# Recurrent cells written out by chunk, with the transpositions, the state update, the means and the squares of a chunk placed inside the next chunk

## The chip, the core and the metric

The kernel runs on one core of a Trainium2 chip. A time is the device time of one execution in microseconds (us); the kernel before took 1595.79 us as the median of three runs (1593.08 to 1596.27). The profile was taken on one more execution, which took 1590.89 us. Names of engines: PE is TensorE's matmul stream (PEld its weight loads), DVE is VectorE, ACT is ScalarE, POOL is GpSimd, SP is the engine that issues most DMAs. The granted clock (PEclk) is given as a share of full speed: 1.00 is 2.4 GHz and 0.50 is 1.2 GHz.

## What is computed

The input is a table `x` of 3327 rows of 128 values and an adjacency matrix of 3327 x 3327. A graph layer with three attention heads and two gated recurrent cells adds to `x`; then a transformer block (attention with 4 heads and a mixture of 8 experts, 2 chosen for each row) adds to the result. The change lies in the two recurrent cells and in what follows them directly:

```python
def _gru_cell(x, hstate, Wih, Whh, bih, bhh):
    gi = x @ Wih.T + bih
    gh = hstate @ Whh.T + bhh
    ir, iz, inn = jnp.split(gi, 3, axis=1)
    hr, hz, hn = jnp.split(gh, 3, axis=1)
    r = jax.nn.sigmoid(ir + hr)
    z = jax.nn.sigmoid(iz + hz)
    n = jnp.tanh(inn + r * hn)
    return (1.0 - z) * n + z * hstate
...
edge_output = _gru_cell(node_support, h, edge_Wih, edge_Whh, edge_bih, edge_bhh)
node_output = _gru_cell(edge_support, h, node_Wih, node_Whh, node_bih, node_bhh)
return de[:, None] * edge_output + dn[:, None] * node_output
...
x = x + _L0_gnn_ref(_layernorm(x, axis=-1), adj, adj, ...)
x = x + _L0_ffn_ref(_layernorm(x, axis=-1)[None], ...)[0]
```

Both diagonals `de` and `dn` are that of the same matrix. The mean and the sum of squares of each row of the new `x` are what the next layer norm needs.

## The kernel before

The 3327 rows are padded to 26 blocks of 128. The program is a sequence of stages, each a block of instruction streams, one per engine, with semaphores between them; a stage begins when the one ahead of it has ended on all engines. Each engine works through its stream in the order in which it is written. There is no scheduler: the order in the code is the order on the engine.

The stage of the change is `gru_program`. The rows stand in the free dimension there: `NS` and `E` hold the two cells' inputs (128 features on the partitions, all rows along the free dimension), `HT` (`HTR` in the code) the state, `OT` the sum of the two cells' outputs. The rows are worked through in seven chunks (`QCH`): six of four blocks (512 columns) and a last one of two blocks (256 columns). For each chunk c there are two cells, g = 0 (edge) and g = 1 (node).

- PE, `gates` (L1123 to L1133): six matmuls for each cell into four PSUM banks, 4g to 4g+3; banks 4g+2 and 4g+3 hold the two parts of the candidate. A matmul in 32 bit runs as two instructions.
- ACT, `act` (L1147 to L1159): two sigmoids of a cell (L1154), later its tanh (L1158).
- DVE, `cells` (L1175 to L1207): `u_pre` in two steps (L1181, L1184), then after the tanh the mixture in three or four (L1189, L1192, and L1196 for g = 0, L1202 and L1206 for g = 1).

A loop on each engine (`chunk_loop`, L1229) runs the six full chunks, and the last chunk stands behind it. Only after the loop and the last chunk come three further loops over the seven chunks, which the three engines run beside each other: PE transposes `OT` (L1140, one matmul with the identity for each block), DVE adds the transposed blocks times the diagonal to `X` and gets each row's sum from the same instruction (L1213), and then the negative mean (L1217); ACT squares the centred rows and sums them (L1165). PE's semaphores are `u_slot` (a PSUM bank of candidates is free), `u_o` (a cell of `OT` is done) and `u_x2` (a block of `X` is updated).

The stage behind it (`qkv_program`) begins with the square root of the sums of squares (L1338), so it needs the last chunk's squares.

Of the kernel before, what the change touches and what calls it, by code (L numbers as in the profile page):

```python
# [5 lines left out]
P = 128  # L6
N = 3327
NB = (N + P - 1) // P
NP = NB * P
C = 128  # L10
# [10 lines left out]
BANK = 512  # L21
# [28 lines left out]
QCH = [(4 * c, min(4, NB - 4 * c)) for c in range((NB + 3) // 4)]  # L50

ALU = mybir.AluOpType
ACT = mybir.ActivationFunctionType
# [5 lines left out]
ds = bass.ds  # L59
# [1037 lines left out]
def gru_program(nc, t, T):  # L1097

    NS, X, HTR, EST, OT = (T[k] for k in ("NS", "X", "HTR", "EST", "OT"))
    nk = len(QCH)  # L1100
    with ExitStack() as ctx:
        sem = lambda name: ctx.enter_context(nc.semaphore(name))
        tile = lambda name, shape: ctx.enter_context(nc.sbuf_tensor("u_" + name, shape, F32))
        ps = ctx.enter_context(nc.psum_tensor("u_ps", [P, 8, BANK], F32))
        wi, wh, bi, bh, brz = T["wi"], T["wh"], T["bi"], T["bh"], tile("brz", [P, 2, 3])
        rz, pre, cand, mix = (tile(n, [P, 2, 2 * BANK]) for n in ("rz", "pre", "cand", "mix"))
        s_in, s_brz, s_slot, s_mm, s_rz, s_pre, s_cand, s_mix, s_o, s_to, s_x2, s_gfree = map(
            sem, ("u_in", "u_brz", "u_slot", "u_mm", "u_rz", "u_pre", "u_cand",
                  "u_mix", "u_o", "u_to", "u_x2", "u_gfree"))
        s_mean = sem("u_mean")  # L1110
        s_gw = T["s_gw"]
        block = ctx.enter_context(nc.Block())

        @block.sync
        def _(sp):
            sp.dma_start(X, t["x"].rearrange("(b p) c -> p b c", p=P)).then_inc(s_in, 16)
            sp.wait_ge(s_in, 16)

        @block.tensor
        def _(pe):  # L1120
            pe.wait_ge(s_gw, 16 * 8)

            def gates(c0, c, w):  # L1123
                for g, src in enumerate((NS, EST)):
                    pe.wait_ge(s_slot, 2 * c + g + 1)
                    b = 4 * g
                    s, h = src[:, ds(c0, w)], HTR[:, ds(c0, w)]
                    for k in range(2):
                        pe.matmul(ps[:, b + k, 0:w], wi[:, g, k * C:(k + 1) * C], s, start=True, stop=False)
                        pe.matmul(ps[:, b + k, 0:w], wh[:, g, k * C:(k + 1) * C], h, start=False, stop=True)  # L1130
                    pe.matmul(ps[:, b + 2, 0:w], wi[:, g, 2 * C:3 * C], s, start=True, stop=True)
                    pe.matmul(ps[:, b + 3, 0:w], wh[:, g, 2 * C:3 * C], h, start=True,
                              stop=True).then_inc(s_mm, 1)  # L1133
            chunk_loop(pe, gates)
            for k, (b0, nb) in enumerate(QCH):
                pe.wait_ge(s_o, max(2 * nk - 1, 2 * k + 2))
                if k >= 2:
                    pe.wait_ge(s_x2, QCH[k - 2][0] + QCH[k - 2][1])
                for b in range(nb):
                    m = pe.transpose(ps[:, k % 2, b * P:(b + 1) * P], OT[:, (b0 + b) * P:(b0 + b + 1) * P],  # L1140
                                     T["eye"][:])
                m.then_inc(s_to, 1)

        @block.scalar
        def _(a):
            a.wait_ge(s_brz, 1)

            def act(c0, c, w):
                for g in range(2):
                    b = 4 * g  # L1150
                    a.wait_ge(s_mm, 2 * c + g + 1)
                    a.wait_ge(s_gfree, 2 * c + g + 1)
                    for k in range(2):
                        i = a.activation(rz[:, g, k * BANK:k * BANK + w], ps[:, b + k, 0:w], ACT.Sigmoid,  # L1154
                                         bias=brz[:, g, k:k + 1])
                    i.then_inc(s_rz, 1)
                    a.wait_ge(s_pre, 4 * c + 2 * g + 2)
                    a.activation(cand[:, g, 0:w], pre[:, g, 0:w], ACT.Tanh,  # L1158
                                 bias=bi[:, g, 2:3]).then_inc(s_cand, 1)  # L1159
            chunk_loop(a, act)  # L1160
            for k, (b0, nb) in enumerate(QCH):
                a.wait_ge(s_mean, k + 1)
                away = (mix, pre)[b0 // 16].rearrange("p g (b c) -> p (g b) c", c=C)
                for b in range(b0, b0 + nb):
                    a.activation(away[:, b % 16, :], X[:, b, :], ACT.Square,  # L1165
                                 bias=T["nmean"][:, b:b + 1], accum_out=T["spread"][:, b:b + 1])

        @block.vector
        def _(v):
            v.sem_inc(s_slot, 2)  # L1170
            v.sem_inc(s_gfree, 2)
            v.wait_ge(s_gw, 16 * 8)
            v.tensor_tensor(brz[:], bi[:], bh[:], ALU.add).then_inc(s_brz, 1)

            def cells(c0, c, w):  # L1175
                for g in range(2):
                    b = 4 * g
                    m = 2 * c + g
                    v.wait_ge(s_rz, m + 1)

                    v.scalar_tensor_tensor(pre[:, g, 0:w], ps[:, b + 3, 0:w], bh[:, g, 2:3],  # L1181
                                           rz[:, g, 0:w], ALU.add, ALU.mult).then_inc(s_pre, 1)
                    v.wait_ge(s_pre, 2 * m + 1)
                    v.tensor_tensor(pre[:, g, 0:w], pre[:, g, 0:w], ps[:, b + 2, 0:w],  # L1184
                                    ALU.add).then_inc(s_pre, 1)
                    v.wait_ge(s_pre, 2 * m + 2)
                    v.sem_inc(s_slot, 1)
                    v.wait_ge(s_cand, m + 1)
                    v.tensor_tensor(mix[:, g, 0:w], HTR[:, ds(c0, w)], cand[:, g, 0:w],  # L1189
                                    ALU.subtract).then_inc(s_mix, 1)  # L1190
                    v.wait_ge(s_mix, 3 * m + 1)
                    v.tensor_tensor(mix[:, g, 0:w], mix[:, g, 0:w], rz[:, g, BANK:BANK + w],  # L1192
                                    ALU.mult).then_inc(s_mix, 1)
                    v.wait_ge(s_mix, 3 * m + 2)
                    if g == 0:
                        v.tensor_tensor(OT[:, ds(c0, w)], mix[:, g, 0:w], cand[:, g, 0:w],  # L1196
                                        ALU.add).then_inc(s_mix, 1)
                        v.wait_ge(s_mix, 3 * m + 3)
                        v.sem_inc(s_o, 1)
                        v.sem_inc(s_gfree, 1)  # L1200
                    else:
                        v.tensor_tensor(mix[:, g, 0:w], mix[:, g, 0:w], cand[:, g, 0:w],  # L1202
                                        ALU.add).then_inc(s_mix, 1)
                        v.wait_ge(s_mix, 3 * m + 3)
                        v.sem_inc(s_gfree, 1)
                        v.tensor_tensor(OT[:, ds(c0, w)], OT[:, ds(c0, w)], mix[:, g, 0:w],  # L1206
                                        ALU.add).then_inc(s_o, 1)  # L1207
            chunk_loop(v, cells)
            v.wait_ge(s_in, 16)
            for k, (b0, nb) in enumerate(QCH):  # L1210
                v.wait_ge(s_to, k + 1)
                for b in range(b0, b0 + nb):
                    v.scalar_tensor_tensor(X[:, b, :], ps[:, k % 2, (b - b0) * P:(b - b0 + 1) * P],  # L1213
                                           T["dcol"][:, b:b + 1], X[:, b, :], ALU.mult, ALU.add,
                                           accum_out=T["sums"][:, b:b + 1]).then_inc(s_x2, 1)
                v.wait_ge(s_x2, b0 + nb)
                v.tensor_scalar(T["nmean"][:, b0:b0 + nb], T["sums"][:, b0:b0 + nb], -1.0 / C, None,  # L1217
                                ALU.mult).then_inc(s_mean, 1)


def turned_to(engine, s_tr, s_out, ps, dst, scale):

    for k, (b0, nb) in enumerate(QCH):
        engine.wait_ge(s_tr, k + 1)
        engine.activation(dst[:, b0 * P:(b0 + nb) * P], ps[:, k % 2, 0:nb * P], ACT.Copy,
                          scale=scale).then_inc(s_out, 1)


def chunk_loop(engine, body):  # L1229

    full = NP // BANK
    with engine.Fori(0, full) as c:
        body(c * BANK, c, BANK)
    body(full * BANK, full, NP - full * BANK)


def stack_parts(sp, T, g):
# [900 lines left out]
def build(nc, t, out):  # L2138

    with ExitStack() as ctx:  # L2140
# [7 lines left out]
        with ExitStack() as graph:  # L2148
# [19 lines left out]
            with ExitStack() as c1:  # L2168
# [26 lines left out]
                with ExitStack() as c6:  # L2195
                    big = lambda name: c6.enter_context(nc.sbuf_tensor(name, [P, NP], F32))[:]
                    T["X"] = XR[:]
                    T["OT"] = big("OT")
                    gru_program(nc, t, T)
# [116 lines left out]
```

## Time and profile before

| what | value |
|---|---|
| median of three runs | 1595.79 us |
| profiled execution, device time | 1590.89 us |
| its span, first to last instruction | 1589.1 us |
| mean granted clock | 0.940 |
| stage of the cells: first matmul to last square | 776.1 to 864.8 us |
| its chunks, first matmul to last matmul | 776.1 to 846.1 us |
| its transpositions, updates and squares | 849.8 to 864.8 us |

The device time is 1.8 us longer than the span. The stage of the change takes 88.7 us of the span. The rest of the span runs other stages, ahead of it and behind it.

### The profile page before, as it was taken

How to read it: one execution, taken by the hardware profiler on the slowest of the kernel's cores; microseconds unless marked ns; L12 is line 12 of the kernel's file. 1: busy time of each engine (PE TensorE's matmuls, PEld its weight loads, DVE VectorE, ACT ScalarE, POOL GpSimd, SP SyncE). 2: the span in 40 equal slices, each digit the busy share in tenths (PEclk: the TensorE clock that was granted, in tenths of full speed). 3: DMA queues.
4: the chain of work that ended last, by engine and by line, in shares of the span. 5: the costliest groups of instructions: out<-in, count | busy, mean ns of one | idle time of the engine just before them, and what ended most of it. 6: DMA issues, size and time to landing. Idle time of an engine off the chain costs nothing. (4 is left out here: it accounts for less than half of the span.)

```text
span 1589.1 us, 23184 instructions
## 1 busy us (share of the span) xinstructions
PE 1410.3 (89%) x9608; PEld 714.3 (45%) x9608; DVE 1061.0 (67%) x1503; ACT 658.0 (41%) x578; POOL 101.3 (6%) x109
## 2 busy tenths in 40 slices
PE   4898996699999999999895687898989999899992
PEld 4343346544444444444343343333333333477771
DVE  5565653698888888887277868778686765035654
ACT  3000000576776777677255221343434544443330
POOL 0000000000000000000000000000000003600356
PEclk9899997899999999999996859999999999999996
DMA  4576740423222322310101235000000001111223
GB/s 165 185 254 195 252 139 1 178 86 116 100 86 91 124 86 86 114 58 0 46 0 54 80 75 178 2 2 2 2 1 2 2 1 57 48 54 54 78 85 101
DMA packets 58588, 128.70 MB, mean 81 GB/s; under 512 B 6853, under 2 KB 43757, under 8 KB 54765
## 3 DMA queue, kind: packets, MB, share of 16 engines
q1 hardware_dynamic: 55149, 120.31, 22.8%
q0 software_dynamic: 3328, 6.82, 1.4%
q8 instruction: 80, 1.31, 0.3%
q14 instruction: 31, 0.25, 0.1%
HBM read 109.52 MB, written 13.76 MB: 78 GB/s over the span
## 5 line engine op out<-in xcount | busy, mean ns | idle before, releaser
L659 PE MATMUL m_G<-room,m_hw 128*128 128x512 f32 (+1 forms) x1092 | 441.2, 563 | 6.3 <-DVE room L601 6.3
L659 PEld LDWEIGHTS m_G<-room,m_hw 128*128 128x128 f32 x1092 | 208.1, 191 | 241.3 <-issue 224.8
L1651 DVE TENSOR_REDUCE t_pm<-t_M 128x1 f32<-128x512 f32 (+3 forms) x392 | 232.2, 630 | 99.4 <-PE t_M L1483 62.7
L1608 ACT ACTIVATE t_pt<-t_S 128x2048 f32<-128x2048 f32 (+1 forms) x98 | 166.5, 1699 | 270.5 <-PE t_S L1540 174.0
L1483 PE MATMUL t_M<-KA,QA 96*32 96x512 bf16 (+3 forms) x1568 | 138.6, 376 | 30.0 <-DVE t_pm L1651 25.0
L313 PE MATMUL a_ps<-a_at,H 128*128 128x512 f32 (+1 forms) x364 | 157.9, 587 | 0.0
L601 DVE TENSOR_TENSOR room<-room 128x3328 f32<-128x3328 f32 x42 | 150.8, 3619 | 7.5 <-ACT room L629 4.8
L595 DVE TENSOR_SCALAR room<-NM,Ecol 128x3328 f32<-128x3328 f32 x52 | 101.6, 1953 | 63.3 <-PE m_G L659 62.8
L1483 PEld LDWEIGHTS t_M<-KA,QA 96*32 96x32 bf16 x1568 | 39.0, 96 | 167.2 <-DVE t_pm L1651 144.1
L631 ACT ACTIVATE room<-room 128x3328 f32<-128x3328 f32 x26 | 77.4, 2976 | 80.6 <-DVE room L595 80.6
L1532 PE MATMUL t_S<-Q,K 32*128 32x512 f32 (+3 forms) x880 | 105.9, 561 | 2.2 <-ACT t_pt L1608 1.2
L313 PEld LDWEIGHTS a_ps<-a_at,H 128*128 128x128 f32 x364 | 69.4, 197 | 83.7 <-issue 83.0
L1560 PE MATMUL t_O<-t_pt,V 128*32 128x512 f32 (+3 forms) x880 | 95.1, 517 | 0.6 <-ACT t_rec L1601 0.5
L1568 PE MATMUL t_D<-t_pt,ones 128*32 128x512 f32 (+3 forms) x880 | 94.5, 514 | 0.0
L634 ACT ACTIVATE room<-NM,EcolN 128x3328 f32<-128x3328 f32 x26 | 80.0, 3076 | 14.8 <-PE m_G L659 14.8
L629 ACT ACTIVATE room<-room 128x3328 f32<-128x3328 f32 x26 | 77.4, 2977 | 20.0 <-DVE room L595 20.0
L306 ACT COPY NS<-a_ps 128x1792 f32<-128x1792 f32 (+1 forms) x2 | 3.1, 1545 | 199.4 <-PEq L370 199.4
L1754 POOL DMA_INDIRECT xtable<-R,x_slot x52 | 50.5, 971 | 523.1 <-DVE x_slot L1848 507.9
L260 DVE TENSOR_SCALAR room<-a_at 128x1792 fp8e4<-128x1792 f32 (+1 forms) x52 | 53.4, 1026 | 37.0 <-DMA a_at<-in_adjT 36.1
L637 ACT ACTIVATE room<-room 128x3328 f32<-128x3328 f32 x26 | 77.4, 2978 | 0.8
L1957 DVE TENSOR_TENSOR e_hh<-e_sg,e_ps 128x341 f32<-128x341 f32 x66 | 33.7, 510 | 60.4 <-ACT e_sg L2024 51.0
L2024 ACT ACTIVATE e_sg<-e_ps 128x341 f32<-128x341 f32 x66 | 30.1, 456 | 89.8 <-PE e_ps L2094 89.7
(291 smaller groups left out, 1741.6 us busy)
## 6 DMA issues: line engine op xcount, KB each, us to landing
a_at<-in_adjT SPq DMA_DIRECT2D x26, 896.0 KB, 4.7
room<-in_adjT SPq DMA_DIRECT2D x14, 1664.0 KB, 6.6
a_at<-in_adjT SPq DMA_DIRECT2D x26, 768.0 KB, 4.3
XR<-in_adjT SPq DMA_DIRECT2D x6, 1664.0 KB, 7.1
H<-in_adjT SPq DMA_DIRECT2D x6, 1664.0 KB, 6.7
e_xt<-xtable SPq DMA_DIRECT2D x15, 256.0 KB, 3.0
ytable<-e_y SPq DMA_DIRECT2D x15, 256.0 KB, 2.4
q_cs<-in_rope SPq DMA_DIRECT2D x1, 3328.0 KB, 10.9
```

What stands on the lines that cost most here:

```text
L313: m = pe.matmul(ps[:, a:a + w], H[:, b.row, :], at[:, b.slot, a:a + w], start=b.start, stop=False, skip_group_check=True)
L595: v.tensor_scalar(ys[n % NY], NM[:, h, :], Ecol[:, b * EROWS + h:b * EROWS + h + 1], 0.0, ALU.add, ALU.min).then_inc(s_z, 1)
L601: v.tensor_tensor(ys[n % NY], ys[n % NY], slots[b % NA], ALU.mult).then_inc(s_w, 1)
L629: a.activation(ys[n % NY], ys[n % NY], ACT.Exp).then_inc(s_y, 1)
L634: a.activation(ys[(n + 2) % NY], NM[:, 2, :], ACT.Relu, scale=-1.0, bias=EcolN[:, b * EROWS + 2:b * EROWS + 3]).then_inc(s_relu, 1)
L659: m = pe.matmul(G[:, k, 0:w], hw[:, b % 2, h * C:(h + 1) * C], ys[n % NY][:, c0:c0 + w], start=(n == 0), stop=(n == HEADS * NB - 1), skip_ ...
L1483: m = pe.matmul(bank[r:r + HD, 0:w], QA[0:STACK, h, q + r:q + r + HD], KA[0:STACK, h // REP, kc * BANK:kc * BANK + w], start=True, stop=no ...
L1532: pe.matmul(S[:, h, j * w + col:(j + 1) * w], K32[r, kb * P:(kb + 1) * P], Q32[r, q0 + col:q0 + w], start=j == 0, stop=False, skip_group_c ...
L1560: pe.matmul(O[r, col:w], V[:, kb, g:g + HD], pt[:, n % 2, h, j * w + col:(j + 1) * w], start=n == first[c], stop=False, skip_group_check=T ...
L1568: m = pe.matmul(D[HD * h:HD * (h + 1), col:w], T["ones"][:, 0:HD], pt[:, n % 2, h, j * w + col:(j + 1) * w], start=n == first[c], stop=Fal ...
L1608: a.activation(pt[:, n % 2, :, col:w], S[:, :, col:w], ACT.Exp, scale=float(HD) ** -0.5).then_inc(s_e, 1)
L1651: v.tensor_reduce(pm[:, kc, h, s:s + 1], bank[:, 0:w], AX, ALU.max).then_inc(s_mr, 1)
```

## The change

The loop on each engine is written out, chunk by chunk. The transposition, the update with the mean, and the squares of chunk c-1 are moved from behind all chunks to a place inside chunk c:

- PE transposes chunk c-1 between the six matmuls of cell 0 and those of cell 1 of chunk c, into bank 7, and waits for `u_o` ahead of that. Bank 7 is also the last one that cell 1 writes, so that its last matmul waits for `u_x2`, the update's last block.
- DVE updates `X` and gets the means of chunk c-1 between cell 0 and cell 1 of chunk c.
- ACT squares the rows of chunk c-1 behind the tanh of cell 1 of chunk c, into a tile of its own (`away`).
- The last chunk's transposition (bank 0), update and squares stand behind everything.

```diff
+        away = tile("away", [P, NB, C])
...
-            def gates(c0, c, w):
+            def turn(k, bank):
+
+                b0, nb = QCH[k]
+                pe.wait_ge(s_o, 2 * k + 2)
+                for b in range(nb):
+                    m = pe.transpose(ps[:, bank, b * P:(b + 1) * P], OT[:, (b0 + b) * P:(b0 + b + 1) * P],
+                                     T["eye"][:])
+                m.then_inc(s_to, 1)
+
+            for c, (b0, nb) in enumerate(QCH):
+                c0, w = b0 * P, nb * P
                 for g, src in enumerate((NS, EST)):
                     pe.wait_ge(s_slot, 2 * c + g + 1)
                     b = 4 * g
-                    s, h = src[:, ds(c0, w)], HTR[:, ds(c0, w)]
+                    s, h = src[:, c0:c0 + w], HTR[:, c0:c0 + w]
+                    if g and c:
+                        turn(c - 1, b + 3)
...
                     pe.matmul(ps[:, b + 2, 0:w], wi[:, g, 2 * C:3 * C], s, start=True, stop=True)
+                    if g and c:
+                        pe.wait_ge(s_x2, b0)
                     pe.matmul(ps[:, b + 3, 0:w], wh[:, g, 2 * C:3 * C], h, start=True,
                               stop=True).then_inc(s_mm, 1)
-            chunk_loop(pe, gates)
-            for k, (b0, nb) in enumerate(QCH):
-                pe.wait_ge(s_o, max(2 * nk - 1, 2 * k + 2))
-                if k >= 2:
-                    pe.wait_ge(s_x2, QCH[k - 2][0] + QCH[k - 2][1])
...
+            pe.wait_ge(s_slot, 2 * nk)
+            turn(nk - 1, 0)
...
-            def act(c0, c, w):
+            def squares(k):
+
+                b0, nb = QCH[k]
+                a.wait_ge(s_mean, k + 1)
+                for b in range(b0, b0 + nb):
+                    a.activation(away[:, b, :], X[:, b, :], ACT.Square,
+                                 bias=T["nmean"][:, b:b + 1], accum_out=T["spread"][:, b:b + 1])
...
+                if c:
+                    squares(c - 1)
+            squares(nk - 1)
...
-            def cells(c0, c, w):
+            def updated(k, bank):
+
+                b0, nb = QCH[k]
+                v.wait_ge(s_to, k + 1)
+                for b in range(b0, b0 + nb):
+                    v.scalar_tensor_tensor(X[:, b, :], ps[:, bank, (b - b0) * P:(b - b0 + 1) * P],
+                                           T["dcol"][:, b:b + 1], X[:, b, :], ALU.mult, ALU.add,
+                                           accum_out=T["sums"][:, b:b + 1]).then_inc(s_x2, 1)
+                v.wait_ge(s_x2, b0 + nb)
+                v.tensor_scalar(T["nmean"][:, b0:b0 + nb], T["sums"][:, b0:b0 + nb], -1.0 / C, None,
+                                ALU.mult).then_inc(s_mean, 1)
+
+            for c, (first, some) in enumerate(QCH):
+                c0, w = first * P, some * P
                 for g in range(2):
+                    if g and c:
+                        if c == 1:
+                            v.wait_ge(s_in, 16)
+                        updated(c - 1, 7)
...
+            updated(nk - 1, 0)
```

On PE, this is the end of cell 0 and the whole of cell 1 in the loop before (`u_ps` is the PSUM tile, `u_wi` and `u_wh` are weights):

```order
L1132 MATMUL u_ps<-HT,u_wh 128x512
L1125 REGISTER_ALU
L1129 REGISTER_ALU [waits u_slot]
L1129 MATMUL u_ps<-E,u_wi 128x512
L1130 MATMUL u_ps<-HT,u_wh 128x512
L1129 MATMUL u_ps<-E,u_wi 128x512
L1130 MATMUL u_ps<-HT,u_wh 128x512
L1131 MATMUL u_ps<-E,u_wi 128x512
L1132 MATMUL u_ps<-HT,u_wh 128x512
```

And this is the same place of chunk 1 in the changed kernel:

```order
L1147 MATMUL u_ps<-HT,u_wh 128x512
L1129 MATMUL u_ps<-eye,OT 128x128 [waits u_o,u_slot]
L1129 MATMUL u_ps<-eye,OT 128x128 x3
L1142 MATMUL u_ps<-E,u_wi 128x512
L1143 MATMUL u_ps<-HT,u_wh 128x512
L1142 MATMUL u_ps<-E,u_wi 128x512
L1143 MATMUL u_ps<-HT,u_wh 128x512
L1144 MATMUL u_ps<-E,u_wi 128x512
L1147 MATMUL u_ps<-HT,u_wh 128x512 [waits u_x2]
```

Four transpositions with a wait for `u_o` stand between the cells, and the last matmul of cell 1 has a wait for `u_x2`.

On DVE, this is the end of cell 0 and the first instruction of cell 1 in the loop before:

```order
L1196 REGISTER_ALU [waits u_mix]
L1196 TENSOR_TENSOR OT<-u_mix,u_cand 128x512
L1198 REGISTER_ALU
L1179 REGISTER_ALU [waits u_mix]
L1181 SCALAR_TENSOR_TENSOR u_pre<-u_ps,u_bh,u_rz 128x512 [waits u_rz]
```

And this is the same place in chunk 2 of the changed kernel (`XR` is the tile of `X`):

```order
L1226 TENSOR_TENSOR OT<-u_mix,u_cand 128x512 [waits u_mix]
L1193 SCALAR_TENSOR_TENSOR XR,sums<-u_ps,dcol,XR 128x128 [waits u_mix,u_to]
L1193 SCALAR_TENSOR_TENSOR XR,sums<-u_ps,dcol,XR 128x128 x3
L1197 TENSOR_SCALAR nmean<-sums 128x4 [waits u_x2]
L1211 SCALAR_TENSOR_TENSOR u_pre<-u_ps,u_bh,u_rz 128x512 [waits u_rz]
```

The update of the chunk ahead stands between the two cells, and the loop's register instructions are gone.

On ACT, this is the start of the stage before, ahead of the first sigmoid:

```order
L1232 UNCONDITIONAL_BRANCH [waits u_brz]
L1232 ISA
L1154 ACT_TABLE_LOAD [waits u_gfree]
L1154 ACTIVATE u_rz<-u_ps,u_brz 128x512 [waits u_mm]
```

And this is the start of it in the changed kernel:

```order
L1152 UNCONDITIONAL_BRANCH
L1171 ACT_TABLE_LOAD [waits u_gfree,u_mm]
L1171 ACTIVATE u_rz<-u_ps,u_brz 128x512 [waits u_brz]
```

The load of the function table now stands behind the wait for the first matmuls; it is the only one in the stage, where before it stood in the loop's body.

## Rows read from the trace of the kernel before

**Rows 1.** The page, busy time of each engine over the span.

```profile
PE 1410.3 (89%) x9608; PEld 714.3 (45%) x9608; DVE 1061.0 (67%) x1503; ACT 658.0 (41%) x578; POOL 101.3 (6%) x109
```

**Rows 2.** Busy time by stretch (stretch, length, engines' busy us, PEclk, DMA share, GB/s).

```profile
776.00:780.50 4.50, 4.42 (x5) 1.85 (x6) 0.17 (x1) 1.28 (x1) 0.00 (x0) 0.50 0.66 178
788.70:840.20 51.50, 51.50 (x122) 22.81 (x121) 38.16 (x56) 26.28 (x35) 0.00 (x0) 1.00 0.00 0
849.80:864.80 15.00, 6.98 (x26) 4.72 (x26) 10.79 (x65) 10.62 (x53) 0.00 (x0) 0.50 0.00 0
```

**Rows 3.** Timeline of chunks 0 to 2 (start, us, what, [idle before, releaser]).

```profile
783.74 1.26 ACT L1154 ACTIVATE u_rz<-u_ps,u_brz 128x512 f32<-128x512 f32 x2 [5.92 <-PE u_ps L1132]
...
788.69 1.02 PE L1129 MATMUL u_ps<-NS,u_wi 128*128 x2
...
788.89 1.26 ACT L1154 ACTIVATE u_rz<-u_ps,u_brz 128x512 f32<-128x512 f32 x2 [1.62 <-PE u_ps L1132]
788.96 0.69 DVE L1196 TENSOR_TENSOR OT<-u_mix,u_cand 128x512 f32 x1
...
790.19 0.75 DVE L1181 SCALAR_TENSOR_TENSOR u_pre<-u_ps,u_bh,u_rz 128x512 f32<-128x512 f32 x1 [0.54 <-ACT u_rz L1154]
...
793.90 0.69 DVE L1202 TENSOR_TENSOR u_mix<-u_mix,u_cand 128x512 f32<-128x512 f32 x1
...
794.74 0.69 DVE L1206 TENSOR_TENSOR OT<-OT,u_mix 128x512 f32 x1
...
795.35 0.74 DVE L1181 SCALAR_TENSOR_TENSOR u_pre<-u_ps,u_bh,u_rz 128x512 f32<-128x512 f32 x1
...
798.13 1.02 PE L1132 MATMUL u_ps<-HT,u_wh 128*128 x2
...
799.19 1.26 ACT L1154 ACTIVATE u_rz<-u_ps,u_brz 128x512 f32<-128x512 f32 x2 [1.62 <-PE u_ps L1132]
```

**Rows 4.** Timeline of the last chunk, the transpositions, the updates and the squares.

```profile
846.85 0.48 DVE L1181 SCALAR_TENSOR_TENSOR u_pre<-u_ps,u_bh,u_rz 128x256 f32<-128x256 f32 x1
...
848.23 0.82 ACT L1154 ACTIVATE u_rz<-u_ps,u_brz 128x256 f32<-128x256 f32 x2
...
849.27 0.42 DVE L1196 TENSOR_TENSOR OT<-u_mix,u_cand 128x256 f32<-128x256 f32 x1
...
849.81 1.97 PE L1140 MATMUL u_ps<-eye,OT 128*128 128x128 f32 x8 [3.68 <-DVEq L1199]
849.94 0.48 DVE L1181 SCALAR_TENSOR_TENSOR u_pre<-u_ps,u_bh,u_rz 128x256 f32<-128x256 f32 x1 [0.25 <-DVE OT L1196]
...
852.94 0.43 DVE L1206 TENSOR_TENSOR OT<-OT,u_mix 128x256 f32<-128x256 f32 x1
853.29 0.35 DVE L1213 SCALAR_TENSOR_TENSOR XR<-u_ps,dcol,XR 128x128 f32<-128x128 f32 x1
...
854.60 1.09 PE L1140 MATMUL u_ps<-eye,OT 128*128 128x128 f32 x4 [2.82 <-DVE XR L1213]
854.69 0.40 ACT L1165 ACTIVATE u_mix<-XR,nmean 128x128 f32<-128x128 f32 x1 [3.27 <-DVE nmean L1217]
...
859.73 0.66 PE L1140 MATMUL u_ps<-eye,OT 128*128 128x128 f32 x2 [0.20 <-DVE XR L1213]
...
864.61 0.19 ACT L1165 ACTIVATION_READ_ACCUMULATOR u_pre<-XR,nmean 128x1 f32 x1
```

**Rows 5.** Timeline on ACT, a table load inside the loop and the sigmoids behind it.

```profile
792.43 1.28 ACT L1154 ACT_TABLE_LOAD   x1
794.04 1.27 ACT L1154 ACTIVATE u_rz<-u_ps,u_brz 128x512 f32<-128x512 f32 x2 [0.32 <-PE u_ps L1132]
```

**Rows 6.** Busy time by stretch in later stages where PE stops and goes.

```profile
923.00:954.00 31.00, 24.67 (x269) 8.89 (x272) 18.48 (x36) 5.46 (x5) 0.95 (x1) 0.56 0.42 101
954.00:985.00 31.00, 24.35 (x440) 9.44 (x432) 25.06 (x49) 7.04 (x7) 0.00 (x0) 0.99 0.71 222
1075.00:1095.00 20.00, 16.02 (x224) 6.56 (x220) 16.37 (x35) 3.48 (x4) 0.00 (x0) 0.91 0.01 2
```

More of the change, by code:

```diff
@@ L1131, in gates @@
                     pe.matmul(ps[:, b + 2, 0:w], wi[:, g, 2 * C:3 * C], s, start=True, stop=True)
+                    if g and c:
+                        pe.wait_ge(s_x2, b0)
                     pe.matmul(ps[:, b + 3, 0:w], wh[:, g, 2 * C:3 * C], h, start=True,
                               stop=True).then_inc(s_mm, 1)
-            chunk_loop(pe, gates)
-            for k, (b0, nb) in enumerate(QCH):
-                pe.wait_ge(s_o, max(2 * nk - 1, 2 * k + 2))
-                if k >= 2:
-                    pe.wait_ge(s_x2, QCH[k - 2][0] + QCH[k - 2][1])
[L1139 to L1142, printed above, removed]
+            pe.wait_ge(s_slot, 2 * nk)
+            turn(nk - 1, 0)
         @block.scalar
@@ L1146, in _ @@
             a.wait_ge(s_brz, 1)
-            def act(c0, c, w):
+            def squares(k):
[4 more added lines that the diff above has]
+                                 bias=T["nmean"][:, b:b + 1], accum_out=T["spread"][:, b:b + 1])
+            for c, (b0, nb) in enumerate(QCH):
+                w = nb * P
                 for g in range(2):
@@ L1159, in act @@
                                  bias=bi[:, g, 2:3]).then_inc(s_cand, 1)
[L1160 to L1166, printed above, removed]
+                if c:
+                    squares(c - 1)
+            squares(nk - 1)
         @block.vector
@@ L1207, in cells @@
                                         ALU.add).then_inc(s_o, 1)
[L1208 to L1218, printed above, removed]
+            updated(nk - 1, 0)
 def turned_to(engine, s_tr, s_out, ps, dst, scale):
@@ L1226, in turned_to @@
                           scale=scale).then_inc(s_out, 1)
[L1229 to L1234, printed above, removed]
 def stack_parts(sp, T, g):
```

## The prediction

> **What bounds the kernel now.** I read the page's busy times first: PE is busy 89% of the span [rows 1], but that mean says nothing of one stage. So I took busy times by stretch over the cells [rows 2]. From 788.7 to 840.2 PE is busy for all of the 51.5 us at full clock, while DVE has 38.16 and ACT 26.28: in the chunks PE is the bound, and the period of a chunk, from the node cell's sigmoids of one chunk to those of the next, is 799.19 - 788.89 = 10.30 us [rows 3]. That is 24 matmul instructions of 0.429 us, 12 for a cell, 5.15 us. Behind the chunks, from 849.8 to 864.8, PE runs 6.98 us at half clock, DVE 10.79, ACT 10.62 [rows 2]: a tail in which no engine is full, ended by ACT's last square at 864.61 + 0.19 = 864.80 [rows 4]. The change spends PE's fully used chunks in order to shorten that tail. Third I read the timeline, for who waits for whom and how long each handoff takes.
>
> **The period of a chunk after the change.** Nothing is computed that was not computed before; what is new is two waits in PE's stream, and PE works in order. I follow one turn of the ring that they close, from the node cell's sigmoids of chunk c-1 to those of chunk c, for four-block chunks:
>
> - sigmoids to DVE's first step: 790.19 - 788.89 = 1.30;
> - that step to the node cell's last write of OT: 794.74 - 790.19 = 4.55;
> - OT to the edge cell's first step in chunk c: 795.35 - 794.74 = 0.61;
> - edge cell, first step to its write of OT: written out, it has the handoffs of the node cell up to its third mixture step, 793.90 - 790.19 = 3.71 (all [rows 3]);
> - that write to the update: 849.94 - 849.27 = 0.67 for a 0.42 us write, so 0.25 behind its end; with the 0.69 us of a 512-column write 0.94 [rows 3, 4];
> - update's start to PE released: 854.60 - 853.29 = 1.31 [rows 4];
> - PE's last matmul to the next sigmoids: 799.19 - 798.13 = 1.06 [rows 3].
>
> The sum is 13.48 us: 3.18 more than PE's 10.30. The ring holds because both ends are waits of PE: the last matmul of the node cell waits for the update, the update stands behind the whole edge cell of chunk c on DVE, that behind the node cell of chunk c-1, and that waits for the matmuls ahead. Before, DVE's work of a chunk lay beside PE's; now it lies in a row with it.
>
> PE meets both waits. It reaches the transposition when the edge cell's matmuls are issued, 788.69 + 5.15 - 788.89 = 4.95 after the sigmoids; OT is done at 1.30 + 4.55 + 0.69 = 6.54, and PE starts 0.12 later (849.27 + 0.42 to 849.81 [rows 4]), at 6.66. So the first wait costs PE 1.71 us, with the node cell's six matmuls and the next chunk queued behind it, and ACT waiting for those. Four transpositions hold PE 4 x 0.22 = 0.88 at half clock (eight took 1.97, four 1.09 [rows 4]), so 0.44 at full clock. Five matmuls more (4.29) bring it to 11.39, and the update releases it at 1.30 + 4.55 + 0.61 + 3.71 + 0.94 + 1.31 = 12.42: a second wait of 1.03. ACT's four squares, 4 x 0.40 [rows 4], stand behind the tanh and end about when the next sigmoids are due; I count nothing for them, and 0.1 a chunk if they are late.
>
> Five turns of the ring lie between chunk 0 and chunk 5: 5 x 3.18 = **+15.9**.
>
> **The first chunk.** The table load of 1.28 us [rows 5] stood ahead of the first matmuls' wait and now stands behind it, so the first sigmoids, at 783.74 before, come 1.28 later. PE does not feel that, but DVE does: OT of the edge cell moves from 788.96 to 790.24, the node cell's first step to 0.94 behind that, 791.18 for 790.19 [rows 3]: **+1.0**. Bounds: 0 if the handoffs are shorter, 1.3 at most. The Trainium skill (ScalarE: Activation LUTs, What ACT_TABLE_LOAD costs) puts a drain of about 1.38 us behind a load, which would make this some 2.4 us, an estimate from that page. The trace does not agree: the load that began at 792.43 was followed by sigmoids at 794.04, 1.61 us later, of which 0.32 went to a wait for PE [rows 5].
>
> **The tail.** Before, chunk 5's node sigmoids began at 788.89 + 5 x 10.30 = 840.39, and the stage ended 24.41 us later. After, from the same point: 5.85 to the write of OT, 0.61 + 2.42 (846.85 to 849.27) for the edge cell with 256 columns, 0.67 to the update, 1.31 to PE, 1.06 - 0.43 = 0.63 for the narrower last matmul, 0.86 for sigmoids (0.82) and handoff, 3.00 (849.94 to 852.94), 0.43 + 0.12 to PE, 0.66 for two transpositions (859.73). The update of four blocks with the mean took 1.40 to the first square (853.29 to 854.69); for two I take 0.9, and 0.9 for two squares (0.40 each and the read). The sum is 18.36 (all [rows 4], 5.85 from [rows 3]): -6.05. But PE is out of work there from about 2.4, when the edge cell's half-width matmuls are through, to 6.66, 4.3 us; after 3.68 us of idling the clock stood at 0.50 [rows 2, 4]. At half clock the transpositions take 0.88 and five matmuls 4.29, to 11.83, where the update allows 10.86, and the last one 0.43 more: +1.4. So the tail gives **-4.65**, between -6.05 and -4.65.
>
> **The clock inside the chunks.** PE will be busy (10.30 + 0.44) / 13.48 = 80% of a period, in pieces. Three stretches with 79 to 80% of busy PE stood at 0.56, 0.99 and 0.91 [rows 6], so the share alone does not decide. I take the middle one: 0.91 means 18% of the time at half clock, 2.4 us of a period, 1.2 us of work lost, of which the second wait swallows 1.03: 0.2 x 5 = **+1.0**. Bounds: 0 at 0.99; the other end is the rival below. The Trainium skill (TensorE: Matmul & The Clock Gate, A second HAM failure mode: psum-queue depth-cycling) says that short waits between groups of matmuls, as PSUM banks are cycled, can make the clock swing to and fro; by that rule the rival below comes true, at its price. The trace agrees in the first of the three stretches and not in the second.
>
> Gone are the loops' branches, which cost PE nothing (its period is all matmuls [rows 2]), and the table load in the loop's body, which hides behind PE [rows 5]. The written-out code is longer; the trace has no wait for code to price that by, and I take 0.
>
> **Sum:** 15.9 + 1.0 - 4.65 + 1.0 = +13.2 us. On the profiled execution, 1590.89, that is 1604.1; this execution was 4.9 us below the median of the runs, so on 1595.79 I expect **1609.0 us**.
>
> **Rivals.**
> - The clock falls at the wait of every chunk. The spell of half clock at the stage's start took 4.5 us of busy PE [rows 2], which loses 2.25 us of work; less 1.03 of wait that is 1.2 a chunk, 6.1 in all: 15.9 + 1.0 - 4.65 + 6.1 = +18.4, **1614.2**. For it: 0.56 in the first stretch of [rows 6]; against: a wait of 1.71 us is less than half of the 3.68 after which the clock was seen low.
> - Only the first wait binds, and the update is through before PE asks. Then a period is 6.66 + 0.44 + 5.15 + 0.20 = 12.45, +2.15: 5 x 2.15 + 1.0 - 6.05 = +5.7, **1601.5**. Against it stands DVE's order, which puts the edge cell ahead of the update.
> - The other side, not slower: PE meets neither wait and stays the bound. A period is then 10.30 + 0.44, the table load is hidden, and 5 x 0.44 - 6.05 = -3.9 gives **1591.9**. It decides from a ring of 10.74 or less, 2.74 under my 13.48. For it: DVE and ACT have idle time in the chunks; against: that idle time is handoffs of a chain, not room.
>
> **Chances.** Forecast 0.64; the falling clock 0.22; one wait only 0.07; not slower 0.05; the rest, 0.02, is something unseen. A measurement of this kernel can tell about 0.2%, 3.2 us, from no change. The forecast's own range is 1605 to 1612 (squares late, the tail's clock, the runs' spread of 3 us). With most of the falling clock and part of the third case the range is 1602 to 1617. Faster by over 0.2%: 0.04; within: 0.04; slower: 0.92.
>
> **What would show it.** In the changed profile: four transpositions in each chunk with about 1.7 us of idle PE ahead, released by DVE's write of OT; about 1 us ahead of the last matmul of the node cell, released by the update; sigmoids of the node cell 13.5 us apart; the first table load behind the first matmuls; a tail of about 20 us from chunk 5's node sigmoids. I am wrong if the period stays near 10.7, if PE's idle time sits elsewhere, or if PEclk in the chunks is well under 0.9.

## The result and the profile after

The changed kernel takes 1602.01 us (median of 20 runs, 1597.03 to 1611.84) and the kernel before 1593.97 us beside it (20 runs, 1589.81 to 1601.57). The ratio is 1.0057, 95% interval 1.0045 to 1.0069: 9.1 us slower (7.2 to 11.0). The profiled execution of the changed kernel took 1601.75 us at a mean clock of 0.943, with 0.940 before. So the sign is that of the forecast. The time, 1609.0, is 7 us off: the median lies below the forecast's own range of 1605 to 1612, and only just inside the wide one of 1602 to 1617. By the time alone the second rival (one wait only, 1601.5) is nearest; it is the profile that tells the two apart.

The page of the changed kernel, the span and the busy time of each engine:

```profile
span 1599.8 us, 23005 instructions
PE 1410.0 (88%) x9608; PEld 712.1 (45%) x9608; DVE 1062.6 (66%) x1503; ACT 651.9 (41%) x573; POOL 101.0 (6%) x109
```

The line answers to [rows 1]. PE did 9608 instructions in 1410.0 us, before 9608 in 1410.3, in a span that is 10.7 us longer. No work was added. What came is time in which PE has nothing to do.

Where it came is seen in one turn, from the node cell's sigmoids of one chunk to those of the next, on the three engines of the changed kernel (start, us, what, [idle time before it, releaser]). Such a period is called a turn below; the function `turn` in the code, which transposes a chunk, is something else. The rows answer to [rows 3]:

```profile
805.07 1.27 ACT L1171 ACTIVATE u_rz<-u_ps,u_brz 128x512 f32<-128x512 f32 x2 [5.52 <-PE u_ps L1147]
806.36 0.75 DVE L1211 SCALAR_TENSOR_TENSOR u_pre<-u_ps,u_bh,u_rz 128x512 f32<-128x512 f32 x1 [2.95 <-ACT u_rz L1171]
...
810.92 0.69 DVE L1236 TENSOR_TENSOR OT<-OT,u_mix 128x512 f32<-128x512 f32 x1
...
811.53 0.74 DVE L1211 SCALAR_TENSOR_TENSOR u_pre<-u_ps,u_bh,u_rz 128x512 f32<-128x512 f32 x1
811.76 0.63 PE L1129 MATMUL u_ps<-eye,OT 128*128 128x128 f32 x4 [1.58 <-DVE OT L1236]
...
815.23 0.69 DVE L1226 TENSOR_TENSOR OT<-u_mix,u_cand 128x512 f32<-128x512 f32 x1
816.17 0.35 DVE L1193 SCALAR_TENSOR_TENSOR XR<-u_ps,dcol,XR 128x128 f32<-128x128 f32 x1 [0.25 <-DVE OT L1226]
817.40 1.12 PE L1147 MATMUL u_ps<-HT,u_wh 128*128 128x512 f32 x2 [0.72 <-DVE XR L1193]
818.56 0.69 ACT L1171 ACTIVATE u_rz<-u_ps,u_brz 128x512 f32<-128x512 f32 x1 [4.81 <-PE u_ps L1147]
```

The reader is to see the ring: sigmoids at 805.07, DVE's first step at 806.36, the node cell's write of OT at 810.92, the edge cell from 811.53 to its write of OT at 815.23, the update at 816.17, PE's last matmul at 817.40, and sigmoids again at 818.56, 13.49 us later. PE stands idle twice in it, 1.58 us ahead of the transposition (released by DVE's write of OT) and 0.72 us ahead of the last matmul (released by the update of `X`). Before, PE was busy for the whole of such a stretch [rows 2]. The two waits and 0.44 us of transpositions make 2.74 of the 3.19 us that a turn has grown by; the rest lies at the edges of the waits, as two instructions that take 1.02 us begin every 0.86 us as long as PE has work, and that overlap is lost there.

The first chunk of the changed kernel, on ACT, DVE and PE:

```profile
784.92 1.28 ACT L1171 ACT_TABLE_LOAD   x1 [12.44 <-PE u_ps L1147]
786.21 1.27 ACT L1171 ACTIVATE u_rz<-u_ps,u_brz 128x512 f32<-128x512 f32 x2
...
790.03 1.27 ACT L1171 ACTIVATE u_rz<-u_ps,u_brz 128x512 f32<-128x512 f32 x2 [0.29 <-PE u_ps L1147]
792.16 0.75 DVE L1211 SCALAR_TENSOR_TENSOR u_pre<-u_ps,u_bh,u_rz 128x512 f32<-128x512 f32 x1 [0.24 <-DVE OT L1226]
797.55 0.63 PE L1129 MATMUL u_ps<-eye,OT 128*128 128x128 f32 x4 [2.40 <-DVE OT L1236]
```

The table load waits for the first matmuls and then holds the sigmoids for 1.29 us. DVE's first step of the node cell comes 792.16 - 790.03 = 2.13 us after its sigmoids instead of 1.30 [rows 3], 0.83 late, and PE's first wait is 2.40 us and not 1.58.

The tail of the changed kernel, which answers to [rows 4]:

```profile
859.05 1.27 ACT L1171 ACTIVATE u_rz<-u_ps,u_brz 128x512 f32<-128x512 f32 x2 [4.81 <-PE u_ps L1147]
...
865.74 1.09 PE L1129 MATMUL u_ps<-eye,OT 128*128 128x128 f32 x4 [4.14 <-DVE OT L1236]
...
870.70 0.59 PE L1147 MATMUL u_ps<-HT,u_wh 128*128 128x256 f32 x2
871.33 0.84 ACT L1171 ACTIVATE u_rz<-u_ps,u_brz 128x256 f32<-128x256 f32 x2 [4.34 <-PE u_ps L1147]
...
878.04 0.19 ACT L1161 ACTIVATION_READ_ACCUMULATOR u_away<-XR,nmean 128x1 f32 x1
```

From chunk 5's node sigmoids, 859.05, to the last square's end, 878.23, are 19.18 us, before 24.41.

Busy time by stretch in the changed kernel (stretch, length, PE, PEld, DVE, ACT and POOL busy, PEclk, DMA share, GB/s), which answers to [rows 2]:

```profile
777.20:798.80 21.60, 19.18 (x42) 8.48 (x43) 9.23 (x14) 6.53 (x9) 0.00 (x0) 0.89 0.31 82
798.80:804.90 6.10, 6.10 (x12) 2.52 (x11) 3.42 (x12) 0.72 (x1) 0.00 (x0) 0.72 0.01 3
804.90:858.90 54.00, 44.80 (x114) 19.16 (x113) 35.90 (x80) 22.06 (x56) 0.00 (x0) 1.00 0.00 0
858.90:878.20 19.30, 8.91 (x31) 6.68 (x29) 11.04 (x31) 8.49 (x29) 0.00 (x0) 0.71 0.01 2
```

Over the four turns from 804.9 to 858.9 PE is busy 44.80 of 54.00 us and the clock is 1.00. Below 1.00 are the stage's start, a stretch behind the first, longer wait, and the tail.

Here are the stages of all ten profiles, from rows of that kind. A stage goes from the first matmul of the cells to the end of the last square; a turn is the period above; the tail begins at chunk 5's node sigmoids; the rest is what lies between the stage's end and the span's.

| kernel | stage begins | stage, us | turns, us | tail | rest |
|---|---|---|---|---|---|
| before | 776.08 | 88.72 | 10.30 five times | 24.41 | 724.3 |
| before, second profile | 779.61 | 89.40 | 10.30 five times | 24.42 | 724.9 |
| changed | 777.21 | 101.02 | 15.04, 13.49, 13.50, 13.50, 13.49 | 19.18 | 721.6 |
| changed, second profile | 775.97 | 101.11 | 15.03, 13.50, 13.50, 13.49, 13.48 | 19.22 | 728.7 |
| update ahead of the edge cell | 777.02 | 97.34 | 15.03, 12.50, 12.51, 12.50, 12.50 | 19.46 | 726.3 |
| one chunk later | 775.85 | 98.77 | 10.30, 14.84, 13.92, 13.49, 13.49 | 19.90 | 724.6 |
| written out only | 776.84 | 88.76 | 10.30 five times | 24.42 | 726.4 |
| table loaded early | 775.91 | 98.56 | 13.56, 13.49, 13.50, 13.50, 13.49 | 18.16 | 724.5 |
| in the gaps | 775.45 | 84.05 | 10.30, 10.73, 10.79, 10.99, 10.98 | 17.45 | 721.7 |
| in the gaps, squares halved | 779.55 | 83.26 | 10.30, 10.74, 10.74, 10.73, 10.74 | 16.62 | 726.3 |

### The profile page after: what moved, and what is told of

It is laid out like the page before. It is cut to its first block and busy times, and to the rows that moved or that the text cites. A ratio compares the mean times of both kernels' runs of the same rounds, so it can differ in the third digit from the quotient of the medians.

```text
span 1599.8 us, 23005 instructions
## 1 busy us (share of the span) xinstructions
PE 1410.0 (88%) x9608; PEld 712.1 (45%) x9608; DVE 1062.6 (66%) x1503; ACT 651.9 (41%) x573; POOL 101.0 (6%) x109
## 3 DMA queue, kind: packets, MB, share of 16 engines
q8 instruction: 80, 1.31, 0.3%
## 6 DMA issues: line engine op xcount, KB each, us to landing
q_cs<-in_rope SPq DMA_DIRECT2D x1, 3328.0 KB, 10.7
```

## The experiments

All edits but one, which says so, are against the changed kernel, all ratios against the kernel before in runs beside it.

**The loops written out, nothing moved.** Does the writing out cost anything by itself?

```diff
-                    if g and c:
-                        turn(c - 1, b + 3)
...
-                        updated(c - 1, 7)
...
-                if c:
-                    squares(c - 1)
-            squares(nk - 1)
+            for k in range(nk):
+                squares(k)
...
+            for k in range(nk):
+                updated(k, k % 2)
```

PE's transpositions stand behind all chunks in the same way, in banks 0 and 1 alternately.

> The loops written out by chunk as in the change, with transposition, update and squares left behind all chunks as before. Theory: nothing changes, period 10.30 us and stage 88.7 us within 0.5, ratio 1.000 within the noise; the table load behind the first matmuls delays VectorE in chunk 0 by about 0.8 us, which is caught up. Rival (the longer straight code costs by itself, or the late table load is felt to the end): stage 90 us or more.

Measured: 1591.88 us (10 runs), ratio 0.9985 (0.9971 to 0.9999). The stage is 88.76 us, 88.72 before, and every turn 10.30: straight code costs nothing on the path, and neither does, by itself, the table load that stands behind the first matmuls here too (784.56 us). What the change does to the stage comes with the moved work. The ratio, 2.4 us from 1 with the stage the same, also says how far such a comparison may stand off for reasons outside the stage.

**The update ahead of the edge cell.** DVE updates `X` before it begins the chunk's edge cell, so that it no longer stands behind that.

```diff
-                    if g and c:
+                    if not g and c:
```

> The changed kernel with one thing moved: VectorE updates X with chunk c-1 ahead of the edge cell of chunk c instead of behind it. Theory (a ring PE - ScalarE - VectorE closed by the two waits): the second wait, 0.72 us on PE, goes, and the edge cell leaves the ring, which is then 6.66 + 0.44 + 5.15 + 0.20 = 12.45 us instead of 13.50; the stage falls from 101.0 to about 96 us, against the changed kernel 5 us less, against the kernel before still some 4 us slower (1.002 to 1.004). Rival (the clock falls at the waits and costs the time): the period stays above 13 us with PEclk under 0.95 in the chunks. Rival (the update's place does not matter, VectorE's sum of work sets the period): 13.5 us as now.

Measured: 1601.78 us (7 runs), ratio 1.0043 (1.0023 to 1.0063); stage 97.34. One turn on ACT, and the first wait on PE in it and in the next:

```profile
804.89 1.26 ACT L1171 ACTIVATE u_rz<-u_ps,u_brz 128x512 f32<-128x512 f32 x2 [3.26 <-PE u_ps L1147]
...
811.58 0.63 PE L1129 MATMUL u_ps<-eye,OT 128*128 128x128 f32 x4 [1.57 <-DVE OT L1236]
...
817.39 1.26 ACT L1171 ACTIVATE u_rz<-u_ps,u_brz 128x512 f32<-128x512 f32 x2 [1.65 <-PE u_ps L1147]
...
824.08 0.63 PE L1129 MATMUL u_ps<-eye,OT 128*128 128x128 f32 x4 [1.58 <-DVE OT L1236]
```

The second wait is gone, the first stays as it was (1.57, 1.58), and a turn is 817.39 - 804.89 = 12.50. That is the period that the second rival worked out for one wait only, 12.45. So DVE's order, edge cell ahead of update, is what makes the second wait bind: it is worth 13.49 - 12.50 = 1.0 us a turn. The stage is 3.7 us shorter than the changed kernel's and not 5, as the first turn kept its 15.03.

**Transposition, update and squares one chunk later.** The transposition of chunk c-2, whose OT is long done, stands in chunk c, so the first wait goes; the update stays behind the edge cell.

```diff
-                    if g and c:
-                        turn(c - 1, b + 3)
+                    if g and c >= 2:
+                        turn(c - 2, b + 3)
...
-                    if g and c:
-                        pe.wait_ge(s_x2, b0)
+                    if g and c >= 2:
+                        pe.wait_ge(s_x2, QCH[c - 1][0])
...
-                        updated(c - 1, 7)
+                        updated(c - 2, 7)
...
+            updated(nk - 2, 1)
             updated(nk - 1, 0)
```

The squares move by one chunk as well.

> The changed kernel with the transposition, update and squares one chunk later (chunk c-2 inside chunk c; the last two chunks behind everything). OT is then long done when PE transposes, so the first wait (1.58 us) goes. Theory (ring): that wait only moves to the second one, which grows from 0.72 to about 2.7 us, and the period stays at 13.5 us, as the update stands behind the edge cell as before; the stage is about 98 us, since one turn of the ring fewer runs and the tail has four blocks more. Rival (PE's two waits add up, each costs its own idle time): the period falls by 1.58 to 11.9 us and the stage to about 92 us.

Measured: 1604.68 us (4 runs), ratio 1.0079 (1.005 to 1.0109); stage 98.77. PE's waits of chunks 2 to 4, and ACT's sigmoids behind two of them:

```profile
811.71 2.07 PE L1147 MATMUL u_ps<-HT,u_wh 128*128 128x512 f32 x2 [2.88 <-DVE XR L1195]
...
826.58 1.13 PE L1147 MATMUL u_ps<-HT,u_wh 128*128 128x512 f32 x2 [2.48 <-DVE XR L1195]
827.74 1.26 ACT L1172 ACTIVATE u_rz<-u_ps,u_brz 128x512 f32<-128x512 f32 x2 [4.81 <-PE u_ps L1147]
...
840.07 1.12 PE L1147 MATMUL u_ps<-HT,u_wh 128*128 128x512 f32 x2 [2.48 <-DVE XR L1195]
841.23 1.26 ACT L1172 ACTIVATE u_rz<-u_ps,u_brz 128x512 f32<-128x512 f32 x2 [4.81 <-PE u_ps L1147]
```

The wait ahead of the transposition is gone, and the one ahead of the last matmul has grown from 0.72 to 2.48 us: a turn is still 841.23 - 827.74 = 13.49. Whoever had added up the waits would have taken 1.58 off. The change closes two rings, and the longer one sets the period. The shorter goes through the transposition and is what was left in the kernel with the update moved, 12.50; the longer goes through the edge cell and the update, 13.49. The first wait lies beside the longer ring, so that taking it away gains nothing: the time turns up again where that ring closes. The second and third turn, 14.84 and 13.92, are longer: DVE was still 0.3 us late from the table load in the second, and the clock was 0.61 over the 3.6 us behind the wait of 2.88.

**The table loaded early.** A sigmoid of one column ahead of the first chunk draws the table load to the place where ACT is idle anyway.

```diff
             a.wait_ge(s_brz, 1)
+            a.activation(away[:, 0, 0:1], brz[:, 0, 0:1], ACT.Sigmoid)
```

> The changed kernel with one instruction more: a sigmoid of one column ahead of the first matmuls' wait, so that the function table is loaded there. In the changed kernel the first turn of the ring took 15.04 us where the others took 13.50: 0.83 us for the table load, and 0.7 us for a clock that fell to half for 3.4 us after a first wait of PE of 2.40 us (1.58 in the later chunks, after which it stayed full). Theory: the load makes that one wait longer, and the longer wait is what the clock fell after; without it the first turn takes 13.5 us and PEclk stays 1.00 in it, the stage takes 99.5 us. Rival (the first wait of the stage is followed by a fall however long it is): the first turn takes 14.2 us and the stage 100.2 us.

Measured: 1602.66 us (4 runs), ratio 1.0067 (1.0051 to 1.0082). The start of the stage on ACT, and PE's first transposition:

```profile
775.46 1.28 ACT L1155 ACT_TABLE_LOAD   x1 [4.23 <-issue]
...
788.77 1.27 ACT L1172 ACTIVATE u_rz<-u_ps,u_brz 128x512 f32<-128x512 f32 x2 [1.62 <-PE u_ps L1147]
...
795.45 0.63 PE L1129 MATMUL u_ps<-eye,OT 128*128 128x128 f32 x4 [1.58 <-DVE OT L1237]
...
802.33 1.27 ACT L1172 ACTIVATE u_rz<-u_ps,u_brz 128x512 f32<-128x512 f32 x2 [4.88 <-PE u_ps L1147]
```

The first wait is 1.58 us as in every other chunk, and the first turn is 13.56 where the changed kernel has 15.04. The granted clock is 1.00 from 797 to 803. So, by this one profile, the table load behind the wait cost the first turn both parts of its excess: its own 0.83 us and the fall of the clock that followed the longer wait. The stage is 2.5 us shorter, 98.56 where 99.5 was expected; of that 1.5 are the first turn and 1.0 the tail, in which the clock came back earlier (0.86 over the tail, 0.71 in the changed kernel). In the ratio the 2.5 us can't be seen.

**In the gaps.** DVE updates `X` where it waits for the node cell's tanh, and PE transposes behind both cells' matmuls of a chunk, into bank 3, so that the update is due only by the next chunk's end of the edge cell. The table is loaded early as well.

```diff
-                    if g and c:
-                        turn(c - 1, b + 3)
...
-                    if g and c:
-                        pe.wait_ge(s_x2, b0)
+                    if not g and c >= 2:
+                        pe.wait_ge(s_x2, QCH[c - 1][0])
...
+                if c:
+                    pe.wait_ge(s_slot, 2 * c + 3)
+                    turn(c - 1, 3)
...
-                        updated(c - 1, 7)
...
                     v.sem_inc(s_slot, 1)
+                    if g and c:
...
+                        updated(c - 1, 3)
                     v.wait_ge(s_cand, m + 1)
```

The mean follows one instruction later.

> The work of the change put where nobody waits: PE transposes chunk c-1 behind the node cell of chunk c (into bank 3), VectorE updates X in the time in which it waits for the tanh of the node cell, and the function table is loaded by a small sigmoid ahead of the first matmuls. Theory: PE meets no wait and stays the bound, period 10.30 + 0.44 = 10.75 us; the tail is about 19 us from chunk 5's node sigmoids; the stage is some 85 us for 88.7 before, the kernel 3 to 4 us faster than the one before (0.9975 to 0.998). Rival (VectorE has no room: its chain with the update in it becomes the bound): period 11.1 us or more, stage 87 us or more, no difference.

Measured: 1589.26 us (12 runs), ratio 0.9967 (0.9953 to 0.9982); stage 84.05, 4.7 us less than before. The chunks by stretch; then ACT's sigmoids of a node cell, of the next edge cell and of the next node cell, with the last of the four squares, and PE's last two steps of that edge cell:

```profile
798.60:842.00 43.40, 43.40 (x114) 19.48 (x113) 34.32 (x79) 21.95 (x56) 0.00 (x0) 1.00 0.00 0
```

```profile
820.08 1.26 ACT L1172 ACTIVATE u_rz<-u_ps,u_brz 128x512 f32<-128x512 f32 x2 [0.59 <-PE u_ps L1145]
...
823.75 1.02 PE L1142 MATMUL u_ps<-NS,u_wi 128*128 128x512 f32 x2
824.75 1.13 PE L1145 MATMUL u_ps<-HT,u_wh 128*128 128x512 f32 x2
...
826.59 0.38 ACT L1162 ACTIVATE u_away<-XR,nmean 128x128 f32<-128x128 f32 x1
826.97 1.24 ACT L1172 ACTIVATE u_rz<-u_ps,u_brz 128x512 f32<-128x512 f32 x2
...
831.07 1.26 ACT L1172 ACTIVATE u_rz<-u_ps,u_brz 128x512 f32<-128x512 f32 x2 [0.60 <-PE u_ps L1145]
```

PE is busy for all of the 43.40 us. The same work in the same chunks binds nothing once it stands where its engine has time. A turn behind the first is 10.73 to 10.99, where PE's work alone makes 10.74 (10.30 and four transpositions of 0.11). What is above that goes with ACT: the edge cell's matmuls are through at about 825.9, but its sigmoids, at 826.97, follow the last square without idle time and so are 1.1 us late, of which DVE feels 0.65 as a wait for them. With them DVE is late in the chunk, the update too, and the edge cell's last matmul, which waits for the update, begins 824.75 - 823.75 = 1.00 us behind the step ahead of it, where PE's own pace is 0.86. That this is what the excess comes from was tested next.

**In the gaps, with the squares halved.** The same kernel, that in the gaps, with two of the four squares behind the node cell's tanh and two behind the next edge cell's. This edit is against the kernel in the gaps.

```diff
-                if c:
-                    squares(c - 1)
+                    if not g and c >= 2:
+                        squares(c - 2, slice(2, None))
+                if c:
+                    squares(c - 1, slice(0, 2))
+            squares(nk - 2, slice(2, None))
             squares(nk - 1)
```

> The kernel with the update in VectorE's gaps (turns of 10.73 to 10.99 us), with ScalarE's four squares of a chunk in two halves: two behind the tanh of the node cell, two behind the tanh of the next edge cell. Theory: the four squares in a row made the edge cell's sigmoids 0.6 us late from the third turn on; halved, every turn takes 10.73 us, PE's matmuls and transpositions alone, the stage about 83.5 us, ratio to the kernel before 0.996 to 0.998, no measurable difference to the kernel with whole squares. Rival (VectorE's chain sets the period): 10.98 us as before.

Measured: 1585.61 us (5 runs), ratio 0.9951 (0.9938 to 0.9965): 7.8 us less than before (5.6 to 9.9), with the smallest ratio of all kernels here, below both the kernel before and the changed one. The interval overlaps that of the whole squares (0.9953 to 0.9982), so only the stage's rows tell these two apart. The chunks and the tail by stretch, and one turn on ACT:

```profile
803.20:846.20 43.00, 43.00 (x114) 19.83 (x113) 35.04 (x81) 22.09 (x57) 0.00 (x0) 1.00 0.00 0
846.20:862.80 16.60, 7.18 (x34) 5.23 (x32) 12.49 (x41) 8.61 (x29) 0.00 (x0) 0.82 0.00 1
```

```profile
813.98 1.26 ACT L1172 ACTIVATE u_rz<-u_ps,u_brz 128x512 f32<-128x512 f32 x2 [0.76 <-PE u_ps L1145]
...
824.72 1.27 ACT L1172 ACTIVATE u_rz<-u_ps,u_brz 128x512 f32<-128x512 f32 x2 [0.84 <-PE u_ps L1145]
```

A turn is 824.72 - 813.98 = 10.74, and no turn is longer: PE alone is the bound, and the late squares were what had been above it. A bound by DVE's own chain of two cells and an update falls with this.

**The changed kernel and the kernel before, profiled again.** Both unchanged, to see which differences between two profiles belong to the kernel.

> The changed kernel once more, for a second profile: the stage was 101.0 us in the first and 88.7 in the kernel before, 12.3 us more, where 20 runs gave 1.0057, 9.1 us. Theory: the stage's length repeats within 0.8 us (turns of 13.5 us; only the falls of the clock vary), and what differs from one execution to the next lies in the unchanged stages behind it, which took 721.6 to 726.4 us in six profiles of five kernels. Rival (the stage itself varies, and the first profile had a long one): a stage of 98 to 99 us.

> The kernel before once more, for a second profile: stage 88.7 us within 0.3 (the chunks are full of matmuls, the tail runs at half clock), and the stages behind it between 721 and 727 us, by the clock's falls alone.

Measured: the changed kernel 1605.02 us (4 runs), ratio 1.0066 (1.0048 to 1.0085), profiled execution 1607.66; the kernel before 1595.91 in the one run. Turns and tails came out the same (the table above). The stage is 101.11 for 101.02 in the changed kernel, and 89.40 for 88.72 in the kernel before, which is more than the 0.3 that was expected: the 0.7 us lie in the first chunk, which ran longer at half clock (0.78 on the mean from its first matmul to the node sigmoids, 0.83 in the first profile). The rest of the program did not repeat so: it took 728.7 us for 721.6 with the changed kernel, in code that the change doesn't touch. The same window in the attention stage, in the first and in the second profile of it (their stages of the cells end 1.15 us apart):

```profile
920.00:1000.00 80.00, 61.30 (x810) 29.33 (x812) 60.00 (x122) 17.37 (x21) 0.95 (x1) 0.81 0.48 134
```

```profile
920.00:1000.00 80.00, 64.33 (x758) 29.13 (x756) 57.14 (x110) 16.76 (x20) 0.95 (x1) 0.70 0.47 134
```

In 80 us PE got through 810 instructions in the one and 758 in the other, at a clock of 0.81 and 0.70. Over the ten profiles the rest lies between 721.6 and 728.7 us, in no order that follows the stage's length; the part ahead of the stage varies as well, by 4.2 us (775.45 to 779.61).

## Why the prediction was right or wrong, point by point

**The ring: right.** Predicted 13.48 us a turn, measured 13.49 and 13.50 in four turns of five. Its pieces hold to 0.1: 0.61 for OT to the edge cell's first step, 3.70 for that to its write of OT (3.71), 0.94 to the update, then 1.23 to PE (1.31) and 1.16 to the sigmoids (1.06). That it is a ring, and not two waits that add up, is shown: with the first wait taken away the period stayed at 13.49, with the update moved it fell to 12.50, and with both ends in idle time it was 10.74. The waits themselves are smaller than worked out, 1.58 for 1.71 and 0.72 for 1.03. The squares, counted at nothing, cost nothing: the last one of a turn ends at 810.14, and the edge cell's sigmoids begin at 810.22, when its matmuls are due.

**The first chunk: right in its mechanism.** The table load moved behind the wait and made DVE 0.83 us late, inside the bounds of 0 to 1.3 and near the 1.0. The Trainium skill (ScalarE: Activation LUTs, What ACT_TABLE_LOAD costs) adds a drain to the load's time. The trace doesn't agree in this chunk either: the sigmoids at 786.21 begin 1.29 us behind the load's start at 784.92.

**The clock in the chunks: the mechanism missed, the size near by accident.** Counted were 0.2 us in each turn, from a stretch at 0.91. Measured is 1.00 in all turns but the first, and there a fall that cost some 0.7 us: the first turn is 1.55 above 13.49, of which the table load explains 0.83. The rival in which the clock falls at every wait (1614.2) is refuted. The Trainium skill (TensorE: Matmul & The Clock Gate, A second HAM failure mode: psum-queue depth-cycling) tells of a clock that swings to and fro as PE idles briefly between groups of matmuls. These four turns don't bear that out: with waits of 1.58 and 0.72 us in each the granted clock stayed at 1.00 for 54 us. What the prediction didn't see is that the two terms hang together: the fall follows the wait of 2.40 us that the table load makes, and without the load's delay both were gone (13.56).

**The tail: a term mis-sized.** Predicted -4.65 and bounded by -6.05, measured 19.18 - 24.41 = -5.23. The step that was off is the clock: half clock was taken for all of PE's work behind its long wait. It was 0.50 from 865.7 to 870.3 and had risen by the last matmul, so that the sigmoids began 871.33 - 870.70 = 0.63 us behind that and not 1.06; this is 0.43 of the 0.58. With the table loaded early the clock rose earlier, and the tail was 18.16, close to the 18.36 that had been worked out for the full clock.

**The sum.** In the stage 5 x 3.19 + 1.55 - 5.23 = 12.27 by the first profile, whose stage is 101.02 - 88.72 = 12.30 longer; +13.2 had been predicted. By the means of two profiles each it is 101.07 - 89.06 = 12.0.

**From the stage to the whole kernel: the step that failed.** The sum was carried over to the median in full. Against 1609.0 the median is 7.0 us less: 1.8 because the kernel before came out at 1593.97 in these runs and not at 1595.79, and 5.2 because the medians differ by 8.0 and not by 13.2. Of the 5.2, 1.2 lie in the stage (12.0 for 13.2) and 4.0 outside it. The ratios give 9.1 us (7.2 to 11.0) and, in the second comparison, 10.5 (7.6 to 13.5), where the stage alone is 12.0. Two explanations are left. One is scatter: stages behind the cells differ by 7 us between two executions of one kernel as their clock falls or not, and a kernel with the same stage as before came out 2.4 us below it. The other is that the later end of the cells changes at which moments the next stages meet such a fall, and that 1.5 to 2.9 us of the 12.0 are given back there. For the second speaks the first profile of the changed kernel, whose rest is 2.7 us shorter than before's; against it the second, whose rest is 3.8 us longer than that of the second profile of before. Nor do all ten profiles show any giving back: on the mean the rest is 725.1 us in the five with a long stage (97 to 101 us) and 724.7 in the five with a short one (83 to 89), though with a scatter of 7 us that excludes little. Which it is stays open. That the stage grew by the moved work, and not by the writing out of the loops alone, is shown.

**The rivals.** One wait only did not happen, though its time, 1601.5, came nearest to the median: that is chance, as both waits are in the trace. Its arithmetic came true when the update was moved (12.50 for 12.45). The not-slower case, a turn of 10.74 with PE as the bound, did not happen either; the kernel in the gaps nearly reaches it, and the one with the squares halved does.

## What to carry to other kernels

Work that is moved into a stage whose bound is one engine can cost that engine not the moved work (here 0.44 us a turn) but the longest ring that its new waits close: follow one turn from a result back to itself, through every engine that the moved work stands behind, and compare the sum with the bound's own period; adding up or removing single waits misled here. Put a moved piece where its engine waits anyway (here DVE's wait for the tanh), and its consumer as late as a free buffer allows, so that the ring gets slack: the same work went from 13.49 to 10.74 us a turn. Here the function table was loaded where the first call stood, so a call of one column ahead of the first real wait took the load off the path.

## What the runs showed of the hardware

- PE's granted clock stayed at 1.00, the level of 2.4 GHz, with idle time of 1.58 and 0.72 us in every turn of 13.5 us.
- The length of a wait alone doesn't decide on a fall. Three waits of 2.48 us, in the kernel with all one chunk later, left the clock at 1.00. Waits of 2.40 us ahead of chunk 1's transposition were followed by a fall in both profiles of the changed kernel (0.72 and 0.73 over some 6 us behind the wait) and in the one with the update first (0.75 over 6.9 us), and so was the wait of 2.88 us above (0.61 over 3.6 us), whose matmul took 2.07 us for 1.13. What else takes part was not found.
- Executions of unchanged stages differ by up to 7.1 us (721.6 to 728.7) between profiles of kernels whose fastest and slowest stage of cells lie 18 us apart, and by just as much between two profiles of one kernel. A single pair of spans can't tell a change of that size in this program; the stage's own rows, which repeat within 0.1 us once the first chunk's clock is taken apart, can.
